# Mixture-of-experts stage of a GNN + FFN kernel: every token through all eight experts, or only its two, sorted by expert

### Which function is being tuned?

```python
# x: (6250, 256) float32. One message passing layer over 100000 edges, then one FFN layer.
x = x + gnn(layernorm(x), ...)          # node update: h + silu([h, agg] @ uW1 + ub1) @ uW2 + ub2
tokens = layernorm(x)
logits = tokens @ router_w.T            # 8 experts
rw, re = top_k(softmax(logits), 2)
rw = rw / max(rw.sum(-1), 1e-12)
combine = zeros(N, 8).at[arange(N), re].set(rw)
y = tokens
for e in range(8):
    h = gelu(tokens @ w1[e] + b1[e])
    y = y + combine[:, e:e+1] * (h @ w2[e] + b2[e])
x = x + y
```

### What was edited?

While `update` runs, the routing is done on VectorE in batches of five bins (33 small instructions a batch), and each token gets two places: its rank within each of its two experts' regions in DRAM. GpSimd scatters the normalized row (256 values, plus 4 words whose first says where the result belongs) to both, 126 rows a DMA. The copy of `agg` and that of `tokens_t` are gone, the sum into `node_rows` goes from GpSimd to VectorE and the `agg_t` copy from VectorE to ScalarE; the loops are written out. Blank rows fill each region up to a tile. `experts` then runs a fixed 56 tiles of 256 rows, each with its expert and its offset read from a table into registers: load, transpose, split, the same three-matmul products, a bias matmul per half, and two scatters of the results. The new block `combine` loads each bin's two result rows and adds them with their shares.

```diff
+XROW = D + 4
+MOE_SHIFT = 8
+MOE_TILE = 1 << MOE_SHIFT
+MOE_TILES = (2 * NODES - EXPERTS) // MOE_TILE + EXPERTS
+REGION = NODES + MOE_TILE
+BATCH = 5
+BATCHES = [(s, BATCH) for s in range(0, BINS - BATCH, BATCH)] + [(BINS - BATCH, 3), (BINS - 2, 2)]
+HELD = 5 * BATCH
...
+        dram["by_expert"] = nc.dram_tensor("by_expert", (EXPERTS * (REGION + MOE_TILE), XROW), F32).ap()
+        dram["y_rows"] = nc.dram_tensor("y_rows", (2 * ROWS + 2 * EXPERTS * MOE_TILE, D), F32).ap()
...
+                update(nc, t, dram, node_rows, ident, w, shares, tile_e, tile_off)
+                experts(nc, dram, ident, w, tile_e, tile_off)
+            combine(nc, dram, node_rows, shares, out)
...
@@ update, SyncE @@
+                if n == 2 * R:
+                    sp.wait_ge(blank_set, 2)
+                    sp.dma_start(dram["by_expert"][E * REGION:, :].rearrange("(u p i) n -> p u i n", p=P, i=2), blank[:]
+                                 ).then_inc(spare_stored, 16)
...
+            for e in range(E):
+                at = sp.value_load(tail[0:1, e:e + 1], min_val=0, max_val=(E - 1) * REGION + NODES)
+                sp.dma_start(dram["by_expert"][ds(at, MOE_TILE), :].rearrange("(p i) n -> p i n", i=2), blank[:, e]
+                             ).then_inc(tail_stored, 16)
...
@@ update, GpSimd @@
+            def normal(g):
+                q = g % R
+                hold(pool, stats_ready, g + 1)
+                nc.gpsimd.tensor_scalar(mv[0:BIN, q, 1:2], mv[0:BIN, q, 1:2], 1.0, LN_EPS, ALU.mult,
+                                        ALU.add).then_inc(eps_added, 1)
+                pool.wait_ge(eps_added, g + 1)
+                nc.gpsimd.tensor_tensor(rstd[0:BIN, q, :], mv[0:BIN, q, 1:2], half[0:BIN, :], ALU.pow
+                                        ).then_inc(rstd_ready, 1)
+            def name_rows(b, k):
+                s, size = BATCHES[b]
+                at = s % HELD
+                nc.gpsimd.iota(token[0:BIN, at:at + size, D:D + 1].bitcast(I32), [[BIN, size], [0, 1]],
+                               base=s * BIN + k * ROWS, channel_multiplier=1).then_inc(id_set, 1)
+            def send(g, k, arrived):
+                n = BIN if g < BINS - 1 else LAST
+                nc.gpsimd.indirect_dma_start(
+                    dram["by_expert"], bass.IndirectOffsetOnAxis(ap=place[0:n, k, g:g + 1], axis=0),
+                    token[0:n, g % HELD, :], None).then_inc(arrived, 16)
+            names = 0
+            for n in range(STEPS):
+                if due(n - 5):
+                    normal(n - 5)
...
+                for b, (s, size) in enumerate(BATCHES):
+                    i = n - (s + size - 1 + 14)
+                    if i == 0:
+                        if s >= HELD:
+                            used = batch_of(s + size - 1 - HELD)
+                            pool.wait_ge(second_landed[used % (HELD // BATCH)], landed(used, HELD // BATCH))
+                        name_rows(b, 0)
+                        names += 1
+                        pool.wait_ge(id_set, names)
+                        hold(pool, placed, b + 1)
+                    if 0 <= i < size:
+                        send(s + i, 0, first_landed[b % 2])
+                    if i == size:
+                        pool.wait_ge(first_landed[b % 2], landed(b, 2))
+                        name_rows(b, 1)
+                        names += 1
+                        hold(pool, id_set, names)
+                    if size <= i < 2 * size:
+                        send(s + i - size, 1, second_landed[b % (HELD // BATCH)])
...
@@ update, ScalarE @@
+                g = n - 1
+                if due(g):
+                    act.wait_ge(agg_turned, g + 1)
+                    if g >= TURNED:
+                        act.wait_ge(v_ready, g - TURNED + 1)
+                    nc.scalar.activation(agg_t[:, g % TURNED], turned_view(ps_at), ACT.Copy).then_inc(agg_t_ready, 1)
...
+                g = n - 9
+                if due(g):
+                    act.wait_ge(l_ready, g + 1)
+                    if g >= 2 * BATCH:
+                        act.wait_ge(shifted, batch_of(g - 2 * BATCH) + 1)
+                    nc.scalar.activation(logits[0:BIN, g % (2 * BATCH), :], ps_l[0:BIN, 0:E], ACT.Copy).then_inc(l_kept, 1)
+                b = batch_at(n, 10)
+                if b is not None:
+                    p = prob[0:BIN, 0:BATCHES[b][1], :]
+                    act.wait_ge(shifted, b + 1)
+                    nc.scalar.activation(p, p, ACT.Exp).then_inc(exp_ready, 1)
...
@@ update, TensorE @@
+                b = batch_at(n, 13)
+                if b is not None:
+                    s, size = BATCHES[b]
+                    pe.wait_ge(masks, 2)
+                    pe.wait_ge(hot_ready, b + 1)
+                    if b:
+                        pe.wait_ge(placed, b)
+                    ranks = ps_r[0:BIN, 0:size * E]
+                    pe.matmul(ranks, before[0:BIN, 0:BIN], both[b % 2][0:BIN, 0:size, :].rearrange("p b e -> p (b e)"),
+                              start=True, stop=False)
+                    pe.matmul(ranks, ones[0:BIN, 0:BIN], earlier[0:BIN, s:s + size, :].rearrange("p b e -> p (b e)"),
+                              start=False, stop=True).then_inc(ranked, 1)
...
@@ update, VectorE @@
+                ins.then_inc(route_step, 1)
+                dve.wait_ge(route_step, steps[0])
...
+            def softmax(b):
+                s, size = BATCHES[b]
+                p = prob[0:BIN, 0:size, :]
+                dve.wait_ge(exp_ready, b + 1)
+                then(nc.vector.tensor_reduce(low[0:BIN, 0:size], p, AX_X, ALU.add))
+                then(nc.vector.reciprocal(total[0:BIN, 0:size], low[0:BIN, 0:size]))
+                then(nc.vector.tensor_tensor(p, p, wide(total, size), ALU.mult))
+            def pick(b, k):
+                size = BATCHES[b][1]
+                p, a, idx = prob[0:BIN, 0:size, :], work[0:BIN, 0:size, :], index[0:BIN, 0:size, :]
+                h = hot[b % 2][k][0:BIN, 0:size, :]
+                then(nc.vector.tensor_reduce(best[k][0:BIN, 0:size], p, AX_X, ALU.max))
+                then(nc.vector.tensor_tensor(a, p, wide(best[k], size), ALU.is_lt))
+                then(nc.vector.scalar_tensor_tensor(out=a, in0=a, scalar=float(E), in1=idx, op0=ALU.mult,
                                                     op1=ALU.add))
+                then(nc.vector.tensor_reduce(low[0:BIN, 0:size], a, AX_X, ALU.min))
+                then(nc.vector.tensor_tensor(h, idx, wide(low, size), ALU.is_equal))
                 if k == 0:
+                    then(nc.vector.scalar_tensor_tensor(out=p, in0=h, scalar=-2.0, in1=p, op0=ALU.mult, op1=ALU.add))
...
+            def set_places(b):
+                s, size = BATCHES[b]
+                a = work[0:BIN, 0:size, :]
+                rank = both[b % 2][0:BIN, 0:size, :]
+                dve.wait_ge(ranked, b + 1)
+                dve.wait_ge(hot_ready, b + 1)
+                then(nc.vector.tensor_tensor(rank, ps_r[0:BIN, 0:size * E].rearrange("p (b e) -> p b e", e=E),
+                                             region[0:BIN, 0:size, :], ALU.add))
+                for k in range(2):
+                    then(nc.vector.tensor_tensor(a, rank, hot[b % 2][k][0:BIN, 0:size, :], ALU.mult))
+                    then(nc.vector.tensor_reduce(place_f[0:BIN, k, 0:size], a, AX_X, ALU.add))
+                nc.vector.tensor_copy(place[0:BIN, :, s:s + size], place_f[0:BIN, :, 0:size]).then_inc(placed, 1)
...
+                g = n - 7
+                if due(g):
+                    dve.wait_ge(h2_ready, g + 1)
+                    nc.vector.tensor_tensor(node_rows[0:BIN, g, :], token[0:BIN, g % HELD, 0:D], x1[0:BIN, g % R, :],
+                                            ALU.add).then_inc(sum_ready, 1)
...
@@ experts, T = MOE_TILES, X, Y, R = 8, 4, 4: SyncE, GpSimd, ScalarE, TensorE, VectorE @@
+            for k in range(T):
+                if k >= X:
+                    sp.wait_ge(x_turned, k - X + 1)
+                    sp.wait_ge(y_sent[k % X], 32 * (k // X))
+                at = sp.value_load(tile_off[0:1, k:k + 1], min_val=0, max_val=E * REGION + (E - 1) * MOE_TILE)
+                sp.dma_start(x[:, k % X], dram["by_expert"][ds(at, MOE_TILE), :].rearrange("(p i) n -> p i n", i=2)
+                             ).then_inc(x_in[k % X], 16)
...
+            for k in range(T):
+                hold(pool, y_kept, k + 1)
                 for i in range(2):
+                    nc.gpsimd.indirect_dma_start(
+                        dram["y_rows"], bass.IndirectOffsetOnAxis(ap=x[:, k % X, i, D:D + 1].bitcast(I32), axis=0),
+                        y[:, k % Y, i, :], None).then_inc(y_sent[k % X], 16)
...
+            for n in range(T + 4):
+                if due(n):
+                    e = expert(act, n)
+                    if n >= 2:
+                        act.wait_ge(h_ready, n - 1)
+                    nc.scalar.activation(w1_hi[:, n % 2].rearrange("p c n -> p (c n)"),
```

(262 more changed lines are left out.)

626 lines of the change are left out of this document (258 added, 368 removed).

### What did one profiled run look like?

One profiled execution on the slowest core, in us unless ns is written; L12 is line 12 of the kernel. 1 busy time (PEld: TensorE's weight loads), 2 busy tenths in 40 slices (PEclk: granted clock), 3 DMA queues, 4 the chain that ended last, 5 costly groups with the idle time before them and its releaser, 6 DMA issues. The chain is left out here.

```text
span 2940.0 us, 71060 instructions
## 1 busy us (share of the span) xinstructions
PE 2410.7 (82%) x17442; PEld 2252.2 (77%) x17443; DVE 2230.1 (76%) x6896; ACT 1852.6 (63%) x4148; POOL 1589.7 (54%) x2124
## 2 busy tenths in 40 slices
PE   0000990089999999999999999999979699999999
PEld 0000880079999999999999999999869599999999
DVE  9991670279999999999999999999846755555555
ACT  5430220168888888888888888888835555555554
POOL 0017777568788787887878878788725300000000
PEclk9999995589999999999999999999989899999999
DMA  4000450022222222222222222222343100000000
GB/s 147 0 2 9 128 147 9 12 87 73 71 74 72 71 71 71 73 72 71 73 71 72 73 71 72 71 73 71 68 122 93 27 11 11 11 11 11 11 11 14
DMA packets 110142, 169.39 MB, mean 58 GB/s; under 512 B 27419, under 2 KB 81821, under 8 KB 109960
## 3 DMA queue, kind: packets, MB, share of 16 engines
q0 software_dynamic: 48832, 112.23, 13.7%
q1 hardware_dynamic: 59156, 55.09, 6.2%
q10 hardware_dynamic: 2100, 1.45, 0.2%
HBM read 138.66 MB, written 29.79 MB: 57 GB/s over the span
## 5 line engine op out<-in xcount | busy, mean ns | idle before, releaser
L1010 POOL DMA_INDIRECT rows<-b_rows,dst_row x838 | 838.2, 1000 | 231.3 <-issue 144.8
L1137 PE MATMUL ps_z<-w_hi,t_hi 128*128 128x256 f32 x1676 | 547.1, 326 | 0.0
L1124 PE MATMUL ps_agg<-rows,onehot 128*126 128x256 f32 x1676 | 454.5, 394 | 17.8 <-DVE node_rows L1159 15.0
L1138 PE MATMUL ps_z<-w_lo,t_hi 128*128 128x256 f32 x1676 | 468.0, 279 | 0.0
L1139 PE MATMUL ps_z<-w_hi,t_lo 128*128 128x256 f32 x1676 | 467.7, 279 | 0.0
L1043 ACT ACTIVATE rows<-rows,shift,rstd_m 128x256 f32<-128x256 f32 x838 | 452.7, 588 | 0.2 <-DVE shift L1167 0.2
L1159 DVE TENSOR_TENSOR node_rows<-node_rows,ps_agg 126x256 f32 x838 | 345.5, 412 | 105.3 <-issue 88.1
L438 POOL DMA_INDIRECT sorted_edges<-pay,place x245 | 241.3, 985 | 279.0 <-DVE place L780 199.5
L1070 ACT ACTIVATE rows<-rows 128x512 f32<-128x512 f32 x419 | 265.1, 633 | 187.1 <-DVE rows L1215 182.3
L1124 PEld LDWEIGHTS ps_agg<-rows,onehot 128*126 128x126 f32 x1676 | 281.2, 187 | 73.4 <-DVE node_rows L1159 22.5
L1785 DVE TENSOR_TENSOR g_lo<-g,g_hi 128x504 fp32r<-128x504 f32 x200 | 136.8, 684 | 253.2 <-ACT g_hi L1703 253.2
(11 more groups left out here) (274 smaller groups left out, 5997.3 us busy)
## 6 DMA issues: line engine op xcount, KB each, us to landing
rows<-b_rows,dst_row POOLq DMA_INDIRECT x838
b_rows<-b_out SPq DMA_DIRECT2D x50, 126.0 KB
u_rows<-u_out SPq DMA_DIRECT2D x50, 126.0 KB
xh_rows<-xh_out SPq DMA_DIRECT2D x50, 126.0 KB
u_row<-u_rows SPq DMA_DIRECT2D x50, 126.0 KB
xh_row<-xh_rows SPq DMA_DIRECT2D x50, 126.0 KB
node_rows<-in_x SPq DMA_DIRECT2D x1, 6174.0 KB
out_rows<-node_rows SPq DMA_DIRECT2D x49, 126.0 KB
```

What stands on the lines that cost most here:

```text
L1010: nc.gpsimd.indirect_dma_start(rows[r][:, i, :], None, dram["b_rows"], bass.IndirectOffsetOnAxis(ap=dst_row[:, r, i:i + 1], axis=0)).then_ ...
L1124: mm = pe.matmul(ps_agg[0:BIN, i * D:(i + 1) * D], onehot[:, q, i, 0:BIN], rows[q][:, i, :], start=True, stop=True)
L1137: pe.matmul(z, t_hi[:, k, i, c, :], w2_hi[:, c, :], start=(c == 0), stop=False)
L1138: pe.matmul(z, t_hi[:, k, i, c, :], w2_lo[:, c, :], start=False, stop=False)
```

### What were the times without the change?

| what | value |
|---|---|
| time, median of 3 (lowest to highest) | 2937.9 us (2935.9 to 2941.3) |
| the profiled execution | 2942.1 us, span 2940.0 us |
| TensorE matmul busy | 2410.7 us (82%) |
| VectorE busy | 2230.1 us (76%) |
| ScalarE busy | 1852.6 us (63%) |
| GpSimd busy | 1589.7 us (54%) |
| bytes moved by DMA | 169.39 MB, mean 58 GB/s |
| most moved in one of 40 slices of the span | 147 GB/s |

### What happened to the run time?

The edit saved 5.5% of the run time.

The kernel after takes 2778.2 us (median of 4 runs, 2774.8 to 2779.0) against 2939.3 us; the ratio is 0.9451, 95% interval 0.9436 to 0.9466. The forecast was 2740 us with a range of 2670 to 2815 us.

A forecast was written before the change was run, and what follows sets the result against it. The prediction took the experts as bound by TensorE, before and in the new tiles, and update by GpSimd and VectorE overlapping imperfectly. It summed 2165 + 255 (update) + 233 (experts) + 90 (combine) = 2743 us, predicting 2740 us, range 2670 to 2815.

The forecast's parts named there:

- The tile: Experts: 24 matmuls, 2 for the bias and 4 transposes at 0.121 us make 3.6 us, taken as 3.8; 213 us for 56.
- 20 us for filling and draining the tiles: Experts: 20 us added to the 213 us of 56 tiles for filling and draining the longer chain, 233 us.
- The pace of update: Update: GpSimd's and VectorE's work overlap imperfectly, so a bin takes 4.4 us, 220 us for 50 bins.
- the 4.1 us a bin for GpSimd: Update, GpSimd: 0.7 + 2.6 = 3.3 us a bin with two scatters, plus an estimated 0.8 us for landings it waits for.
- TensorE's clock: TensorE's clock, 0.99 in the experts before, may slip a little where TensorE waits; no time was given for it.
- The end of update: End of update: 35 us for the last batches, blank rows and the table, added to 220 us for the bins.
- The start of update: Start of update: its 255 us were added directly to 2165 us, with no separate term for a later first bin.
- Combine: New combine stage: 19.2 MB, 130 us at 147 GB/s, but more bandwidth expected since nothing else runs: 90 us.
- The strongest way to the slower side: Update and experts: every scatter's landing and register load waited for in series, 7.5 us a bin, 6 us a tile: 3055 us; slower 0.03.
- the theory that the scatters set the pace: Update: GpSimd's scatters set the pace; without them it falls to 3.6 us a bin or less, total 2730 us or less.

### Why was the prediction right in the total, with three terms mis-sized?

**The main cause: 56 tiles in place of 200 units.** The experts stage was bound by TensorE before (busy 592 of 606.5 us) and after (243 of 262 us). The kernel before with 56 of its 200 units left took 2525.7 us, 414 us less, at the old 3.05 us a unit, 171 us for its experts stage. The change gives back 114.5 us in update, 66.3 us in combine and 91 us in experts, whose 56 tiles are dearer than 56 units; 161 us remain, as the total of 2778.2 us shows (forecast 2740, range 2670 to 2815).

**The tile, forecast at 3.8 us from 30 equal instructions of 0.121 us: too cheap.** A tile takes 4.28 us, and the stage 262 us instead of 233. The count was right, the price of two of the 30 was not: with the two bias matmuls of each tile left out (2 rows of weights each) the stage took 216.9 us, 0.40 us less for each of them, where the forecast had 0.12 us. That is about 31 us in all, the size of the miss of this term (29 us). Most of it is not in the matmul itself: the profile has it at 380 ns against 281 for its neighbours, but the product after it is also late. The Trainium skill (TensorE: Matmul & The Clock Gate, "Step-by-step: what each phase is for") says that the time of loading weights scales with columns and not with rows. The trace agrees for the load alone, 181 ns with 2 rows and 187 with 128. The kernel before had two 24-row matmuls one behind the other, and this pair held the products up by 0.39 us beyond four ordinary steps, as much as a single 2-row matmul does beyond three. So the price appears to go with the change from 128 rows to few and back, and not with each matmul that has few. Why is not shown, and no run put the two bias matmuls of a tile side by side.

The forecast's 20 us for filling and draining the tiles held: the stage exceeds 56 x 4.28 us by 22 us. 15 of them lie behind TensorE's last product, at 2695.2 us: the last scatters, and a DRAIN of 9.2 us.

**The pace of update, forecast at 4.4 us a bin with GpSimd's scatters as its larger term: near in size, wrong in its order of causes.** It measured 4.09 us. The step that failed is the 4.1 us a bin for GpSimd, 0.8 of them for waiting on landings: GpSimd waited 6.1 us in all for landings (6 waits, the longest 2.0 us). With all scatters of update removed the first 40 steps from bin to bin took 162.8 us; with them, in the run that only left out the bias matmuls, 163.1 us at the same granted clock; and over all 49 steps the gain was 3.5 us. With 8 of 33 small VectorE instructions per batch removed the same 40 steps took 154.5 us, the kernel gained 10 us of the 18 that I estimate they had cost VectorE, and VectorE waited 10.6 us for GpSimd in a stretch of 120 us. So VectorE's in-order queue carries part of the pace and GpSimd is just below; that it is the only limit is not shown. TensorE's clock is another part that no run isolates: its granted clock over these bins was 0.99 before and 0.89 after, and two runs with the same update took 168.8 us at 0.91 and 163.1 us at 0.95 for 40 steps.

A routing instruction on 126 x 5 values takes 166 ns and one on 126 x 40 takes 204: nearly all of it is per instruction. The Trainium skill (VectorE: DVE Perf Modes, "The TRN2 errata — SBUF-src ops pay a fixed extra latency per instruction") states such a fixed part that many small tiles pay again and again; this trace agrees by those two numbers. Before, one routing instruction served all 50 bins in 0.57 us; in batches of five the same step is paid 11 times.

**The end of update, forecast at 35 us: too short.** From the last bin's sum to the first load of experts it is 62.6 us. A bin's scatters are issued some 14 steps and more behind its sum, so 32 of 100 are still to come when the last bin is done; they fill 51 us on GpSimd at about 1.3 us each plus landings. Then GpSimd's closing DRAIN takes 8.2 us, which the forecast did not have. Without the scatters this end took 30.3 us, and the kernel 2731.8 us.

**The start of update was not in the sum.** The forecast began the 50 bins at 2165 us, but the first bin's sum starts at 2184.9 us (before, at 2177.3 us); VectorE waits 10.6 us there for a load. The bins, forecast at 220 us, took 200.4 us from the first sum to the last. Two misses of 20 us cancelled, which was luck. From 2165 us, update took 283 us instead of 255.

**Combine, forecast at 90 us from 19.2 MB: too dear.** It took 66.3 us, in which the DMA engines were 85% busy and moved 290 GB/s; VectorE was busy 43.8 us. The step that failed is the bandwidth, put at some 213 GB/s (19.2 MB in 90 us) by a guess above the 147 GB/s of the busiest slice before. The DMA engines were only 45% busy in that slice (0 to 73.5 us), so it was no limit.

The misses of +29 (experts), +28 (update) and -24 us (combine) add up to +33 us, the distance from the forecast sum of 2743 us to the span of 2776.3 us; that combine's miss took back most of another's was luck too. The strongest way to the slower side that the prediction named, with every landing and register load in series (7.5 us a bin, 6 us a tile), did not happen.

TensorE's granted clock was 0.96 in experts. In update it was 0.79 over the stage, against 0.88 before. From 2400 to 2440 us, where TensorE had next to nothing to do, it was 0.50, the lower of its two levels (1.2 of 2.4 GHz), and from 2440 to 2460 us, with the first tiles, 0.56.

### What carries over to other kernels?

Skipping work by sorting pays for what bounds the stage (TensorE, 344 us here), and is charged on other engines in other stages: price the sorting by counting instructions per batch on the engine with the longest in-order queue, and the end of a software pipeline by how many slow issues (here 32 scatters) still stand in the queue when the last item is done. A matmul with two rows of weights between matmuls with 128 is not a cheap matmul: 112 of them cost 45 us. The traces suggest keeping matmuls with few rows next to each other, which was not tried. A total that fits one theory can come from another term: the run without scatters hit the total of the theory that the scatters set the pace, and only the pace per bin in its trace spoke against it. And two runs of the same stage differed by 6 us over 40 steps, so a few microseconds of pace mean something only at the same granted clock.

### What did the runs show of the hardware that was not expected?

GpSimd's DRAIN at the end of a block grows with the scatters that it issued in that block: 8.2 us after 100 (update), 9.2 us after 112 (experts), 19.0 us after 245 (the edge sort, in both kernels), that is 0.08 us each, and 0.05 us in the change's update without scatters (1.1 us in update before, which issues none). After the 838 gathers of the message stage, which are issued in a loop, it was only 3.9 us; whether the loop or the direction makes that difference was not tried. All engines wait for it, so the two new scattering stages pay 17.4 us for it.
